# Folding the attention's q/k weight with M, moving the 1/std row, and dividing the value sums through a 128x48 tile in a three-stage language-model tower

**Profile.** One profiled execution on the slowest core, in us unless ns is written; L12 is line 12 of the kernel. 1 busy time (PEld: TensorE's weight loads), 2 busy tenths in 40 slices (PEclk: granted clock), 3 DMA queues, 4 the chain that ended last, 5 costly groups with the idle time before them and its releaser, 6 DMA issues.

```text
span 1216.0 us, 21451 instructions
## 1 busy us (share of the span) xinstructions
PE 1114.4 (92%) x6372; PEld 658.9 (54%) x6372; DVE 856.9 (70%) x1984; ACT 722.6 (59%) x991; POOL 429.2 (35%) x455
## 2 busy tenths in 40 slices
PE   1987479999999999999999999999998779999998
PEld 0875324344444444444444444544433469999998
DVE  4877578787777877877778778777773275555662
ACT  0663214666766766676667667666667555555552
POOL 7763460230212202202123022121201177777773
PEclk9999667999999999999999999999999989999999
DMA  6226381224133152251342424413302212222211
GB/s 191 79 61 207 97 174 55 91 80 131 62 97 121 63 130 93 80 139 52 104 115 67 130 84 85 133 50 106 106 27 85 77 45 86 89 81 78 78 52 40
DMA packets 95424, 113.12 MB, mean 93 GB/s; under 512 B 14289, under 2 KB 82608, under 8 KB 95376
## 3 DMA queue, kind: packets, MB, share of 16 engines
q1 hardware_dynamic: 91408, 103.08, 29.8%
q0 software_dynamic: 3968, 9.44, 2.8%
HBM read 66.07 MB, written 44.04 MB: 91 GB/s over the span
## 4 chain that ended last, share of the span: by engine, by line
PE 74%; DVE 10%; POOL 6%; issue 5%; ACT 4%; DMA 1%; ACTq 0%; SPq 0%; DVEq 0%
PE ps L1117 15%; PE ps L1086 12%; PE ps L1104 9%; PE ps L1429 8%; PE ps L1439 6%; DVE mx L963 5%; PE ps L1070 5%; POOL tok L301 5%; PE ps L1138 4%; PE ps L1050 3%; PE ps L1441 3%; PE ps L1125 2%; ACT wide L867 1%; PE ps L639 1%; PE ps L1061 1%
## 5 line engine op out<-in xcount | busy, mean ns | idle before, releaser
L963 DVE TENSOR_REDUCE mx<-ps 128x1 f32<-128x512 f32 x768 | 503.0, 687 | 146.5 <-PE ps L1086 141.9
L867 ACT ACTIVATE wide<-ps 128x1024 f32<-128x1024 f32 x384 | 381.4, 1022 | 57.1 <-PE ps L1104 55.6
L1117 PE MATMUL ps<-wide,kaug 128*32 128x512 f32 x1536 | 184.7, 598 | 1.1 <-ACT wide L867 1.1
L1086 PE MATMUL ps<-k_even,q_even 96*128 96x512 bf16 x384 | 144.4, 402 | 5.6 <-DVE mx L963 4.4
L1086 PE MATMUL ps<-wide 96*128 96x512 bf16 x384 | 137.5, 383 | 4.6 <-DVE mx L963 2.6
L767 POOL TENSOR_TENSOR rstd<-ve,half 128x2 f32<-128x2 f32 x32 | 23.8, 745 | 323.9 <-DVE ve L943 323.9
L775 POOL TENSOR_TENSOR rest<-x,part 128x512 f32<-128x512 f32 x48 | 55.6, 1158 | 229.7 <-ACT part L842 229.7
L1359 ACT ACTIVATE wide<-ps,b 128x512 f32<-128x512 f32 x96 | 66.8, 696 | 99.1 <-PE ps L1429 99.1
L1328 POOL TENSOR_TENSOR act_lo<-wide,act_hi 128x512 fp32r<-128x512 f32 x96 | 121.8, 1301 | 4.2 <-ACT act_hi L1362 4.2
L1429 PE MATMUL ps<-zc,w0c 128*128 128x512 f32 x480 | 120.7, 404 | 2.2 <-DVE zc L653 2.2
L1104 PE MATMUL ps<-wide 98*128 98x512 bf16 x384 | 113.8, 379 | 3.1 <-ACT wide L867 3.1
(11 more groups left out here) (149 smaller groups left out, 1608.8 us busy)
## 6 DMA issues: line engine op xcount, KB each, us to landing
parts_d<-part SPq DMA_DIRECT2D x48, 384.0 KB, 2.6
wide<-parts_d SPq DMA_DIRECT2D x288, 64.0 KB, 2.6
q_even<-parts_d SPq DMA_DIRECT2D x144, 64.0 KB, 2.9
k_even<-parts_d SPq DMA_DIRECT2D x144, 64.0 KB, 3.0
h_d<-h SPq DMA_DIRECT2D x16, 384.0 KB, 2.8
y_d<-z_or_y SPq DMA_DIRECT2D x16, 384.0 KB, 2.7
lnxb<-lnx_d SPq DMA_DIRECT2D x15, 383.2 KB, 4.1
lnx_d<-wide POOLq DMA_DIRECT2D x8, 384.0 KB, 11.3
```

The lines of the kernel that those rows point to most:

```text
L867: act.activation(E[:, u % 2, s % 4, :, :], ps[:, 2 * (s % 2):2 * (s % 2) + 2, :], ACT.Exp, scale=SCALE).then_inc(a_exp, 1)
L963: dve.tensor_reduce(mx[:, k % NT, k // NT:k // NT + 1], ps[:, 4 + k % 2, :], AX_X, ALU.max, negate=True).then_inc(v_mx, 1)
L1086: pe.matmul(ps[:, 4 + k % 2, :], qs[par][0:ST, h, t * P:(t + 1) * P], ks[par][0:ST, h, :], start=True, stop=True).then_inc(t_mx, 1)
L1117: last = pe.matmul(ps[32 * j:32 * j + 32, 6, :], kaug[par][:, t, 4 * (u // 2) + j, :], E[:, u % 2, j, i, :], start=(t == 0), stop=(t == NT ...
```

**Timings so far.**

| what | value |
|---|---|
| time, median of three runs | 1220.23 us |
| the profiled execution: its own time, its span | 1217.68 us, 1216.0 us |
| TensorE (PE) busy | 1114.4 us, 92% of the span |
| VectorE (DVE) busy | 856.9 us, 70% |
| ScalarE (ACT) busy | 722.6 us, 59% |
| GpSimd (POOL) busy | 429.2 us, 35% |
| chain of waits that ended last | PE 74%, DVE 10%, POOL 6%, issue 5%, ACT 4%, DMA 1% |
| mean granted TensorE clock | 0.97 of full speed |

**Reference program.**

```python
# stage 1: tokens. x is (16, 512) token numbers, D = 192, 8 heads of 64
tok = wte[x]
Q = layernorm(tok, ln_w, ln_b) @ W_proj.T
V = tok @ W_val.T
upd = einsum('bhip,bhiq->hpq', Q[:, :, :-2], V[:, :, 2:]) / (B * (S - 2))
trace = 0.99 * trace0 + 0.1 * upd
h = (Q shifted by one token, per head @ trace) @ W_out.T      # = shifted layernorm @ M
# stage 2: attention, 12 heads of 16; the values are the keys
q, k, _ = split((layernorm(h)) @ w_qkv, 3)
weight = softmax(q k.T * 192 ** -0.5)
h = h + (weight @ k) @ w_out
# stage 3: feed-forward, 192 -> 768 -> 192, with masks mixed from alpha_e, alpha_r
h = h + gelu(layernorm(h) @ (w_fc * C0).T + b0) @ (w_proj * C1).T + b1
```

**Modification.** Stage 2 no longer normalises h0 before the projection. The q/k weight has its column mean taken out and is multiplied with M once (`token_fold`), so that the projection reads the shifted lnx, split into high and low fp32r parts (`lx`), and not a transposed z. The factor 1/std is written beside the second lot of maxima in `mroom`, comes out of the same transposes as a row, is spread over 128 partitions by a DMA (`load_rstd`) and multiplied in by VectorE when the projection leaves PSUM (`scale`). The value sums are no longer transposed: their rows of sums go through DRAM into a 128x48 tile, VectorE takes one reciprocal of it, the reciprocals go back through DRAM, spread over the rows of each head (`load_wide`), and VectorE multiplies (`divide`). h0 and the output product become fp32r products of split operands. The start of the attention is written out instead of run as a sequence, five of nine `mix` passes and `mix_end` move to the last batch, and the end of the last batch stands inside the first feed-forward batch. The step tables are new.

```diff
-PROJECT_AT = (8, 10, 11)
-LAST_SUMS_AT = 9
-SUMS_AT = (13, 21)
-HEADS_AT = (14, 15)
+PROJECT_AT = (8, 10, 12)
+HIGH_AT = (13, 14)
+RECIP_AT = 6
+DIVIDE_AT = (11, 13)
+SPLIT_AT = (11, 13)
...
+OUT_USES = [(0, 0), (0, 1), (1, 0), (2, 2), (2, 3), (3, 2)]
...
         def token_vector
-                for ij in range(4, 9):
-                    mix(dve, ij)
...
         def attention_sync
+            def load_rstd(n):
+                wait_apart(sp, v_x, 3 * n, passed)
+                wait_apart(sp, a_r, n + 1, passed)
+                sp.dma_start(rstd_b[:, :], rrow[RSTD:RSTD + 1, :].rearrange("a (o n) -> a o n", o=1)
+                             .to_broadcast([1, P, S])).then_inc(d_rb, 16)
...
+            def store_sums(n, par, g):
...
+                sp.dma_start(rows, (o_pair[par], o_one, o_one)[g][HD:P:2 * HD, :]).then_inc(d_sums[g], 16)
+            def move_up(n, par):
...
+                    sp.dma_start(o_pair[par][32 * j + HD:32 * j + 32, :], o_one[32 * j:32 * j + HD, :]).then_inc(d_up, 16)
+            def load_small(n):
...
+                    wait_apart(sp, d_sums[g], 16 * n + 16, passed)
+                sp.dma_start(sums[:, :], sums_d.rearrange("(a u) n -> a (u n)", u=3)
+                             .rearrange("a (p m) -> (a p) m", m=NH * S // P)).then_inc(d_small, 16)
+            def store_recip(n):
...
+                wait_apart(sp, v_rc, n + 1, passed)
+                sp.dma_start(recip_d.rearrange("(a u) n -> a (u n)", u=3)
+                             .rearrange("a (p m) -> (a p) m", m=NH * S // P), sums[:, :]).then_inc(d_rc, 16)
+            def load_wide(n):
+                wait_apart(sp, v_at, 2 * n, passed)
+                wait_apart(sp, d_rc, 16 * n + 16, passed)
+                for to, at, rows, of in ((recip_pair, 0, 8, HD), (recip_one, 8, 4, 2 * HD)):
+                    sp.dma_start(to[:, :], recip_d[at:at + rows, :].rearrange("(a o) n -> a o n", o=1)
+                                 .to_broadcast([rows, of, S])).then_inc(d_wide, 16)
...
         def attention_gpsimd
+            def lnx_low(n):
+                pool.wait_ge(a_lh, 2 * n + 1)
+                pool.tensor_tensor(lx[:, 2, :], lnxf[:, 0, :], lx[:, 0, :].bitcast(F32), ALU.subtract).then_inc(l_ll, 1)
...
+            def low(n, par, c):
+                pool.wait_ge(a_ah, 2 * n + c + 1)
+                pool.tensor_tensor(atc[:, 2 * c + 1, :], (o_pair[par], o_one)[c][:, :], atc[:, 2 * c, :].bitcast(F32),
+                                   ALU.subtract).then_inc(p_al, 1)
...
         def attention_scalar
-            def zh_copy(n, c, bank=7):
-            def x_copy(n, c, bank=7):
-            def aT_copy(n, c):
+            def lnx_high(n, c):
+                act.copy(lx[:, c, :], lnxf[:, c, :]).then_inc(a_lh, 1)
+            def high(n, c):
+                act.wait_ge(v_x, 3 * n + c + 1)
...
                 act.copy(part[0][:, c, :], x[:, c, :]).then_inc(a_hi, 1)
+            def r_copy(n, bank=7):
...
+                act.copy(rrow[:, :], ps[0:RSTD + 1, bank, :]).then_inc(a_r, 1)
+            def a_high(n, par, c):
+                act.wait_ge(v_at, 2 * n + c + 1)
...
+                act.copy(atc[:, 2 * c, :], (o_pair[par], o_one)[c][:, :]).then_inc(a_ah, 1)
...
         def attention_vector
-            def normalise(n, i):
-            def z_low(n, c, bank=7):
-            def weigh(n, par, g):
+            def scale(n, c, bank=7):
+                dve.wait_ge(t_pr, 3 * n + c + 1)
+                if c == 0:
+                    dve.wait_ge(d_rb, 16 * n + 16)
...
+                dve.tensor_tensor(x[:, c, :], ps[:, bank, :], rstd_b[:, :], ALU.mult).then_inc(v_x, 1)
+            def reciprocals(n):
+                wait_apart(dve, d_small, 16 * n + 16, passed)
+                dve.reciprocal(sums[:, :], sums[:, :]).then_inc(v_rc, 1)
+            def divide(n, par, c):
+                if c == 0:
+                    wait_apart(dve, d_up, 64 * n + 64, passed)
+                    dve.wait_ge(d_wide, 32 * n + 32)
+                heads, recip = ((o_pair[par], recip_pair), (o_one, recip_one))[c]
+                dve.tensor_tensor(heads[:, :], heads[:, :], recip[:, :], ALU.mult).then_inc(v_at, 1)
...
+                            if s in MIX_AT and last:
+                                mix(dve, 4 + MIX_AT.index(s))
+                                if s == MIX_AT[-1]:
                                     mix_end(dve)
...
         def attention_tensor
             def h0_tiles(n, i, t, bank=7):
-                for c in range(2):
-                    last = pe.matmul(ps[:, bank, t * D:(t + 1) * D],
-                                     lnxb[:, c, (2 * i + t) * P:(2 * i + t + 1) * P], M[:, c, :],
-                                     start=(c == 0), stop=(c == 1))
+                for j, (w, l_part) in enumerate(USES):
+                    last = pe.matmul(ps[:, bank, t * D:(t + 1) * D], lx[:, l_part, (2 * i + t) * P:(2 * i + t + 1) * P],
+                                     M_c[:, w, :], start=(j == 0), stop=(j == len(USES) - 1))
...
-            def z_transpose(n, c, bank=7):
-            def o_transpose(n, g):
-            def a_transpose(n, par, c):
             def project(n, c, k, bank=7):
...
-                    last = pe.matmul(ps[:, bank, :], wqk_c[:, w, c * P:(c + 1) * P], zc0[:, z_part, :],
+                    last = pe.matmul(ps[:, bank, :], wqk_c[:, w, c * P:(c + 1) * P], lx[:, l_part, :],
...
             def out_tiles(n, i, t):
-                for c in range(2):
-                    last = pe.matmul(mb[:, t * D:(t + 1) * D], aT[:, c, (2 * i + t) * P:(2 * i + t + 1) * P],
-                                     wout_s[:, c, :], start=(c == 0), stop=(c == 1))
+                for j, (w, a_part) in enumerate(OUT_USES):
+                    last = pe.matmul(mb[:, t * D:(t + 1) * D], atc[:, a_part, (2 * i + t) * P:(2 * i + t + 1) * P],
+                                     wout_c[:, w, :], start=(j == 0), stop=(j == len(OUT_USES) - 1))
```

More of the change, by code:

```diff
@@ L281, in token_sync, with load_here, store_lnx @@
                 sp.wait_ge(a_ln, 2 * NG)
-                sp.dma_start(lnxb[:, :, 1:S], lnx[:, :, 0:S - 1]).then_inc(d_x, 16)
-                for b in range(B // 2):
-                    sp.dma_start(lnx_d[b, :, :, :], lnx[:, :, b * S:(b + 1) * S]).then_inc(d_lnx[b // 4], 16)
+                load_here(sp, 0)
+                store_lnx(sp, range(STORED_FIRST))
+            def load_here(sp, n):
+                for to, at, c, frm, rows in LNX_PIECES:
+                    sp.dma_start(lnxf[at:at + rows, to, 1:S], lnx[frm:frm + rows, c, n * S:(n + 1) * S - 1]).then_inc(d_x, 16)
+            def store_lnx(sp, batches):
+                for b in batches:
+                    sp.dma_start(lnx_d[b, :, :].rearrange("(c p) t -> p c t", c=2), lnx[:, :, b * S:(b + 1) * S]).then_inc(d_lnx[b // 4], 16)
             def token_gpsimd(pool):
@@ L357, in token_vector @@
                 dve.tensor_scalar(t0[:, :, :], t0[:, :, :], DECAY, None, ALU.mult).then_inc(v_wp, 1)
+                dve.wait_ge(t_bw, 2)
                 for c in range(2):
[L360 to L365, removed]
+                    dve.tensor_tensor(wqk_s[:, c, :], wqk_s[:, c, :], ps[0:C, 7, 0:2 * D], ALU.subtract).then_inc(v_wp, 1)
+                for c in range(2):
+                    dve.tensor_copy(wout_c[:, 2 * c, :], wout_s[:, c, :]).then_inc(v_wo, 1)
+                dve.wait_ge(v_wo, 2)
+                for c in range(2):
+                    dve.tensor_tensor(wout_c[:, 2 * c + 1, :], wout_s[:, c, :], wout_c[:, 2 * c, :].bitcast(F32),
+                                      ALU.subtract).then_inc(v_wo, 1)
                 def statistics(r, k, it, i):
@@ L446, in token_tensor @@
                 last.then_inc(t_bw, 1)
+                for c in range(2):
+                    last = pe.matmul(ps[0:C, 7, 0:2 * D], mean[:, :], wqk_s[:, c, :], start=(c == 0), stop=(c == 1))
+                last.then_inc(t_bw, 1)
                 pe.matmul(G_ps[0], zero[:, 0:C], zero[:, :], start=True, stop=False).then_inc(t_G, 1)
                 pe.matmul(G_ps[1], zero[:, 0:C + 1], zero[:, :], start=True, stop=False).then_inc(t_G, 1)
-                pe.wait_ge(g_const, 5)
+                pe.wait_ge(g_const, 6)
                 def group(g, k):
@@ L494, in token_tensor, with token_fold @@
                     for h in range(TH // 2):
-                        last = pe.matmul(M_ps[:, i, :], wpn[:, h, i * C:(i + 1) * C], X[:, h, :],
+                        last = pe.matmul(M_ps[:, i, :], wpn[:, h, i * P:(i + 1) * P], X[:, h, :],
                                          start=(h == 0), stop=(h == TH // 2 - 1))
                 last.then_inc(t_m, 1)
+                for c in range(2):
+                    for h in range(TH // 2):
+                        last = pe.matmul(MT_ps[:, c, :], X[:, h, c * C:(c + 1) * C], wpn[:, h, :],
+                                         start=(h == 0), stop=(h == TH // 2 - 1))
+                last.then_inc(t_m, 1)
+            def token_fold(pe):
```

(233 more changed lines are left out.)

453 lines of the change are left out of this document (233 added, 220 removed), and 10 rows, old and new, of the table MAX_AT.

**Effect.** Change in run time: +14.3%.

The kernel became slower: 1394.15 us, median of four runs (1389.73 to 1399.21), against 1220.03 us before. The ratio is 1.1429 with a 95% interval of 1.1389 to 1.1468. The prediction was 1149 us, range 1115 to 1190.

A forecast was written before the change was run, and what follows sets the result against it. TensorE was taken to bound the attention loop, busy 98.46 us of 100. About 57 us from some 15 batches, 10 ahead of the loop and 4 at its end sum to 71: 1220 - 71 = 1149 us, range 1115 to 1190.

The forecast's parts named there:

- TensorE's work gets smaller: Attention loop: removed transposes save 3.5 us and removed waits 0.70 and 0.59, 4.8 us per batch; fp32r products taken as even.
- new waits of 1 us per batch: Attention loop: scale on VectorE between projection and bf16 split, and maxima crowded into fewer gaps, give back 1 us per batch.
- The way to a slower kernel that the prediction named: Loop: in-order queue's four transfers of sums and reciprocals hold VectorE 6 us a batch, about 1240 us; slower had chance 0.08.
- GpSimd has room: Attention loop: GpSimd gets four more operations but has room for them, and VectorE changes little; no cost was counted.
- The 14 us outside the loop: Ahead of the loop 10 us from moved mixing and an earlier first load; 4 us from last batch's end hidden in feed-forward.

**Why the prediction was wrong.**

The main cause of the 174 us is one transfer. The change spreads the row of 1/std, 2 KB in one SBUF partition, over 128 partitions by DMA, once per batch. That takes 11.5 us, and VectorE, which works in order, stands 7.4 us per batch at the multiplication that needs it and takes no row maxima, for which TensorE waits. With that spread left out of the loop alone the kernel took 1290.7 us, and with everything computed but the row sent through DRAM it took 1292.9 us (the spread then lands in 3.6 us), against 1394.2 us: 101 to 103 of the 174 us. Two smaller costs hide the rest of the gain. With the spread of the reciprocals left out as well the kernel took 1235.4 us, and with the four added GpSimd subtractions also cut to 2 of their 512 columns 1190.4 us. Left out in this order the three give back 204 us, and without them the change is worth about 30 us, where the forecast had 71.

- **TensorE's work gets smaller.** The forecast was 4.8 us of transposes and waits less per batch and 1 us of new waits, 3.8 us net. The transposes and the two waits are gone, but the gain showed only with both spreads left out and the four added GpSimd subtractions cut to 2 columns: 46.0 us per batch against 48.5 before, so 2.5 us. Of the missing 1.3 us the 1 us for new waits is the likely source: in that run VectorE's maxima make 8.0% of the chain of waits from 449 to 499 us, 4.0 us, where the kernel before had 2.9%, 1.5 us. That they do so because of the new order was not tried, and TensorE's own waits for maxima there come to only 7.9 us from 300 to 900 us, so this cause stays open.
- **The step that failed: new waits of 1 us per batch.** The forecast counted in them the multiplication by 1/std (`scale`) as VectorE work between projection and split, and put the transfer that feeds it at nothing. The loop's transfers of 383 to 384 KB in the page before landed in 2.6 to 4.1 us, but those read many partitions or DRAM. This one reads one partition 128 times. It measured 11.5 us, VectorE stood 7.4 us per batch for it, and the queue's next issues were held up to 6.6 us behind it. The loop took 10.0 us per batch more than before, where the forecast had 3.8 us less.
- **The way to a slower kernel that the prediction named was real and second.** It had VectorE wait for sums and reciprocals, 6 us per batch. The spread of the reciprocals lands about 6 us after its issue. VectorE waited 1.2 us per batch for it in the change, where it had already lost time at the 1/std row, and 3.2 us with the row sent through DRAM. Left out on top of the first, this spread gave back another 55 us (1290.7 to 1235.4); left out alone, 42.
- **"GpSimd has room"** counted GpSimd's idle time and not what its operations do to VectorE. VectorE's conversions and subtractions of 128x32 took 0.18 us before and 0.7 to 1.1 us after, just ahead of maxima that TensorE waits for. GpSimd subtractions of 128x512, 1.15 to 1.28 us each, ran beside them: an added one beside the VectorE subtraction, and older ones, put off by two of the added, beside the conversions. With both spreads already out, cutting the four GpSimd subtractions to 2 columns brought 1235.4 down to 1190.4 us. The Trainium skill, "SBUF — State Buffer", section "SBUF: two separate sides", says that a VectorE operation with two inputs in SBUF, or in a two-port mode, shares a port pair with a GpSimd operation that reads SBUF: the one that starts first holds it to its end and the other fully blocks. The traces agree: the VectorE subtraction of two SBUF tiles that runs beside a GpSimd one of 1.26 us lasts 1.31 us.
- **The 14 us outside the loop did not come.** Of these, 10 were to come ahead of the loop and 4 behind it. Ahead of the loop the moved mixing did leave the chain, but two spreads of the 1/std row, 11.1 and 11.4 us, took its place: the loop starts 7.7 us later than before, and 2.4 us earlier than before when the row goes through DRAM. At the end the mixing stands in the last batch, where VectorE does it ahead of that batch's reciprocal, and the batch takes 43.4 us instead of 32.9. The mixing alone does not do it: with the store and the spread of the reciprocals left out and the mixing kept there the batch took 33.2 us. Behind the last batch another 8.3 us were lost; there TensorE stands 12.1 us for the weights `w0c`, whose loads are issued right behind the store of the last reciprocals, and 7.5 us for the last divided sums.
- **The clock.** The granted clock was 1.00 in the loop before and 0.89 to 0.92 in stretches of 100 us after. It read 0.50, the lower of TensorE's two levels (1.2 and 2.4 GHz), from 518 to 522 us, at the end of the 5.90 us in which TensorE stood idle and just behind it, and again from 542 to 544 us, behind a stall of 2.46 us. So a stall costs more than its length: 8 value products took 1.07 us ahead of the long stall and 1.94 us right behind it. With both spreads left out and the GpSimd subtractions cut the clock was 1.00 again.

**What to carry to other kernels.**

Price every new transfer by its source as well as by its bytes: a row of one partition that is read 128 times is not the same transfer as a row of DRAM that is read 128 times. Where an engine works in order and feeds the bounding one, a late operand for a side job stops the main job, so look for room to put the side job's transfer well ahead of the step that reads it (an earlier issue was not tried here). Idle time on GpSimd is not free to use: look at how long VectorE's small operations last while GpSimd runs, since that loss shows as duration and not as a wait.

**What the runs showed of the hardware.**

- 256 KB from one SBUF partition into 128 partitions landed 11.1 to 11.5 us after issue, 23 GB/s by 262,144 B in 11.5 us; from a row of DRAM they landed in 3.1 to 4.1 us. The Trainium skill, "SBUF — State Buffer", section "Door 1: The DMA port swizzle", has 27.6 GB/s, at 1 MiB, for transfers that reach only partitions 0 to 3, and so one port. The measured rate of 23 GB/s at 256 KB is near that, though the traces show no ports.
- While that transfer ran, the second issue behind it on the same queue, 4 KB of maxima that otherwise take 0.67 us to issue, took 6.34 and 6.46 us in the two batches from 500 to 620 us, and 6.62 at most. With the row sent through DRAM, and these issues put ahead of the spread, they took 0.75 us at most. What held them was not tried apart.
